# Routing a tile two steps later in a pipelined attention loop, and another order of the weighted values

## The diff under test

The turning and routing of a tile's kept rows move from step `i - 5` to `i - 7` on PE and ACT, `gamma`, `beta` and `add_norm` from `i - 5` to `i - 6` on POOL, and the loop has one step more. `norm2` on DVE goes behind `subtract`; on ACT `rescale` goes to the end of the step and `norm` ahead of `rows_turned`. The turned rows get columns of their own in `wb`, and the waits follow. In `weigh`, the outer loop is now over the two halves of the heads.

```diff
-LAST = 6
+LAST = 7
...
                     early(stat, i)
-                    run(norm2, i - 5)
                     early(aggr, i)
                     run(scale, i - 4)
                     early(eps, i)
                     run(largest, i - 3)
                     run(subtract, i - 3)
+                    run(norm2, i - 5)
                     run(rotate, i - 2)
...
                     if L == 0:
-                        run(gamma, i - 5)
-                        run(beta, i - 5)
+                        run(gamma, i - 6)
+                        run(beta, i - 6)
...
                     if L == 0:
-                        run(add_norm, i - 5)
+                        run(add_norm, i - 6)
...
-                    A.activation(xT[s], wb[:, 0:2 * W], ACT.Copy).then_inc(te, 1)
+                    A.activation(xT[s], wb[:, D:D + 2 * W], ACT.Copy).then_inc(te, 1)
...
                     run(probs0, i - 4)
                     run(probs1, i - 4)
+                    run(qk_turned, i - 3)
+                    run(norm, i - 1)
+                    run(rows_turned, i - 7)
+                    run(values, i - 2)
+                    run(out_turned, i - 4)
+                    run(logits_out, i - 7)
+                    run(expo, i - 3)
+                    run(turned, i - 1)
                     if L == 0:
                         run(rescale, i - 5)
-                    run(qk_turned, i - 3)
-                    run(rows_turned, i - 5)
-                    run(norm, i - 1)
-                    run(values, i - 2)
-                    run(out_turned, i - 4)
-                    run(logits_out, i - 5)
-                    run(expo, i - 3)
-                    run(turned, i - 1)
...
-                    for hd in range(HH):
-                        for f in range(2):
+                    for f in range(2):
+                        for hd in range(HH):
                             p0 = hd * 128 + f * HALF
...
                 def project_out(t):
                     s = t % 2
                     pe.wait_ge(oed, of(t))
-                    if t >= 1:
-                        pe.wait_ge(lge, of(t - 1))
+                    if t >= 3:
+                        pe.wait_ge(lge, of(t - 3))
...
                 def turn_kept(t):
                     pe.wait_ge(ready, of(t))
+                    pe.wait_ge(h_out, min(t + 3, NT))
+                    if t >= 1:
+                        pe.wait_ge(lge, of(t - 1))
                     for c in range(2):
-                        mm = T.transpose(wb[:, c * W:(c + 1) * W], keep_row(t)[:, c * 128:(c + 1) * 128],
+                        mm = T.transpose(wb[:, D + c * W:D + (c + 1) * W], keep_row(t)[:, c * 128:(c + 1) * 128],
...
-                    run(turn_kept, i - 5)
+                    run(turn_kept, i - 7)
                     run(turn_out, i - 4)
                     run(queries, i - 2)
-                    run(route_rows, i - 5)
+                    run(route_rows, i - 7)
```

## The computation

```python
h = tok(x)                                            # 32 x 37 x 256
h = h + attn0(layernorm(h))                           # rope, causal softmax, Wo
x1 = layernorm(h)                                     # first norm of the block
xn = layernorm(x1) * ln_gamma + ln_beta               # second norm, rescaled: the "kept" rows
logits = clip(xn @ router_w.T, -1e4, 1e4)             # 8 experts, top 2 of a softmax
h = h + x1 + sum_e expert_e(xn * dense_gate[:, e])
...
h = h + attn1(layernorm(h)) + bo                      # layer 1: same attention, window 128 > 37
y = layernorm(h)                                      # kept rows of layer 1, no rescaling
scores = sigmoid(y @ Wr)                              # router of layer 1
```

## Baseline

| | |
|---|---|
| median of 3 runs (lowest to highest) | 585.87 us (585.14 to 586.22) |
| the profiled execution: its own time, its span | 587.77 us, 586.0 us |
| PE busy, share of the span | 485.9 us, 83% |
| DVE, ACT, POOL busy | 278.7, 218.7, 209.1 us |
| mean granted TensorE clock | 0.866 |
| attention loop of layer 0, from its first full steps to its last logits | about 68.7 to 202.4 us |
| attention loop of layer 1, likewise | about 414 to 510 us |

### One profiled run, no edit

One profiled execution on the slowest core, in us unless ns is written; L12 is line 12 of the kernel. 1 busy time (PEld: TensorE's weight loads), 2 busy tenths in 40 slices (PEclk: granted clock), 3 DMA queues, 4 the chain that ended last, 5 costly groups with the idle time before them and its releaser, 6 DMA issues.

```text
span 586.0 us, 11227 instructions
## 1 busy us (share of the span) xinstructions
PE 485.9 (83%) x3840; PEld 289.3 (49%) x3841; DVE 278.7 (48%) x805; ACT 218.7 (37%) x482; POOL 209.1 (36%) x335
## 2 busy tenths in 40 slices
PE   6498978888897315999999999447999998699996
PEld 5384655655565212444443444224667675445554
DVE  0213555554455385333344433134888776174443
ACT  0003544444444102343334433125556654244441
POOL 0201233333234202333333333144444331078885
PEclk9699987777777556999999999858999998589999
DMA  4359910000000020111111111122400000000000
GB/s 166 92 180 416 416 47 10 12 13 11 8 9 10 16 72 27 29 46 45 36 36 45 36 46 32 38 69 66 120 9 2 3 2 0 1 5 21 16 23 22
DMA packets 15202, 33.01 MB, mean 56 GB/s; under 512 B 4057, under 2 KB 9160, under 8 KB 14007
## 3 DMA queue, kind: packets, MB, share of 16 engines
q1 hardware_dynamic: 13046, 26.64, 13.0%
q0 software_dynamic: 2112, 5.79, 3.3%
HBM read 27.07 MB, written 5.36 MB: 55 GB/s over the span
## 4 chain that ended last, share of the span: by engine, by line
PE 68%; issue 11%; POOL 7%; DVE 5%; SPq 3%; DMA 3%; ACT 2%; POOLq 0%; DVEq 0%; ACTq 0%
PE psum L1388 20%; PE psum L723 11%; PE psum L1417 10%; PE psum L313 4%; PE psum L763 3%; PE psum L1397 3%; SPq L258 3%; PE psum L822 3%; PE psum L804 2%; PE psum L774 2%; PE psum L1378 2%; POOL work L550 2%; DMA work<-expert_outputs 1%; PE psum L829 1%; PE psum L742 1%
## 5 line engine op out<-in xcount | busy, mean ns | idle before, releaser
L1388 PE MATMUL psum<-w_gu,work 128*64 (+1 forms) x264 | 130.0, 618 | 3.3 <-ACT work L1199 2.1
L1388 PE MATMUL psum<-work 128*64 128x512 f32 x176 | 85.9, 612 | 0.0
L723 PE MATMUL psum<-wqkv_sb,work 128*111 128x256 f32 (+1 forms) x176 | 82.6, 603 | 0.9 <-ACT work L618 0.9
L1388 PEld LDWEIGHTS psum<-w_gu,work 128*64 128x64 f32 (+1 forms) x264 | 37.8, 155 | 53.3 <-issue 49.0
L1417 PE MATMUL psum<-w_dn,work 128*64 (+1 forms) x264 | 63.4, 383 | 0.8 <-ACT work L1224 0.8
L550 POOL TENSOR_TENSOR work<-work 111x512 f32<-111x512 f32 x22 | 28.2, 1284 | 98.4 <-DVE work L430 87.6
L1224 ACT ACTIVATE work<-psum 128x512 f32<-128x512 f32 (+1 forms) x33 | 19.1, 578 | 98.5 <-PE psum L1397 98.5
L1163 POOL DMA_INDIRECT expert_outputs<-work,dst_u x22 | 27.7, 1259 | 70.7 <-DVE work L1271 70.7
L1417 PEld LDWEIGHTS psum<-w_dn,work 128*64 128x64 f32 (+1 forms) x264 | 37.1, 150 | 17.0 <-issue 4.9
L313 PE MATMUL psum<-w_gu 128*111 128x256 f32 x132 | 33.6, 423 | 13.4 <-DVE h L293 8.4
L723 PEld LDWEIGHTS psum<-wqkv_sb,work 128*111 128x111 f32 x176 | 33.3, 211 | 21.8 <-issue 17.1
(11 more groups left out here) (167 smaller groups left out, 907.3 us busy)
## 6 DMA issues: line engine op xcount, KB each, us to landing
w_gu<-gate_up SPq DMA_DIRECT2D x9, 1024.0 KB, 16.0
w_dn<-down SPq DMA_DIRECT2D x9, 512.0 KB, 17.2
w_gu<-patches SPq DMA_DIRECT2D x11, 333.0 KB, 3.0
work<-expert_outputs SPq DMA_DIRECT2D x10, 222.0 KB
wqkv_sb<-wqkv SPq DMA_DIRECT2D x2, 768.0 KB, 5.7
expert_inputs<-work SPq DMA_DIRECT2D x11, 111.0 KB
out<-work SPq DMA_DIRECT2D x10, 111.0 KB
w_gu<-tok_w SPq DMA_DIRECT2D x2, 384.0 KB, 3.7
```

The source lines that it names most:

```text
L723: mm = T.matmul(b_[0:W, 0:w_], xnT[s][:, c * W:(c + 1) * W], wqkv_sb[:, c, o:o + w_], start=c == 0, stop=c == 1)
L1388: mm = T.matmul(b_[r0:r0 + HR, :], xT[s][:, c * R + r0:c * R + r0 + HR], w_, start=c == 0, stop=c == 1)
```

## On the chip

The edit saved 3.3% of the run time.

The changed kernel takes 566.21 us (median of 4 runs, 564.50 to 567.87) against 585.5 us before (median of 4 runs as well): a ratio of 0.967, 95% interval 0.9634 to 0.9706. It is 19.3 us faster; 558 us with a range of 551 to 572 had been forecast. The profiled execution took 567.87 us, with a span of 566.1 us. In one of the experiments (the fifth), the runs of before that stood beside it spread from 576.07 to 590.83 us and only the two lowest count in its ratio, whose interval is therefore wide.

The account below looks back on a forecast made before the run. The prediction took PE to bound the attention loop in both layers, at a lower clock in layer 0. Gains of 29 and 2 us, less 3 in layer 1 and 0 to 1 for drain, net about -27.5: 558 us, 551 to 572.

Parts of the forecast that it names:

- PE's idling in layer 0's steps and the clock that it costs: Layer 0's attention loop: PE idles 1.23 us ahead of the scores, then the clock drops to half, every step.
- one gap: Layer 0, ahead of the scores: rescale waits 0.87 us, runs 0.60, the copy stands behind it; PE idles 1.23 us.
- slack for the kept rows: Layer 0's routing: after the change the kept rows have a step or more of slack before PE turns them.
- The gain in layer 0: Layer 0's loop: 7 steps from 13.46 to 9.3 us give 29 us, the next step or two 2 more.
- the delayed rotation: VectorE in layer 0: norm2 behind the subtraction delays the rotation by about 1 us, which was expected to fit.
- the other order of the weighted values: Weighted values on PE: halves no longer overlap, 0.28 us more per tile; layer 1 loses 11 x 0.28 = 3 us.
- the longer drain: The end of the loop: the longer drain may cost 0 to 1 us.
- a slower end: Layer 0: a wait on the delayed rotation keeps the clock falling, 6 us of slower weighted values remain: 592 us; slower 0.08.

Follow-up runs that it names:

- the fifth: Rescale put directly behind the copy of turned queries and keys on ScalarE, nothing else, in the kernel before: 575.17 us, ratio 0.9932 (0.9831 to 1.0032).

## Review

### Why the prediction was right, and 8 us too low

**The main cause, as forecast, is PE's idling in layer 0's steps and the clock that it costs.** Before, a step of layer 0 took 13.6 us at a mean granted clock of 0.75; with the change it takes 9.53 at 1.00. Of the 13.6 us PE was busy for 11.72 and idle for 1.88. A step of layer 1, with the same number of matrix products at the full clock, had 8.65 and 0.35, so the lower clock cost about 3.1 us a step and the waits themselves about 1.5. That idling, and not the rest of the edit, carries the time: the kernel before, with nothing changed but useless products on PE in the 1.23 us ahead of the scores, held the clock at 1.00 and took 568.88 us, 17.1 less than 585.95, with more work.

**The forecast named one gap; there were two waits, and the change removes both.** It held the wait of the scores behind ScalarE's rescale responsible for the drop of the clock in every step. The second wait is that for the kept rows, the normalised rows that PE turns for the router. Both stand in the kernel before, in a step of layer 0 (L763 are the scores, L829 turns the kept rows):

```profile
141.22 1.66 PE L763 MATMUL psum<-work 32*37 32x74 f32 x48 [1.23 <-ACT work L637]
143.18 0.63 PE L829 MATMUL psum<-ident_sb,work 111*128 111x111 f32 x2 [0.30 <-POOL work L569]
```

Four kernels in which the weighted values keep their old order, the two halves of the heads in turns, tell the waits apart:

- With both waits (before) the time is 585.95 us, in steps of 13.6.
- With the scores' wait alone, rescale and norm2 back in front and the routing two steps later, it is 572.25. In the trace one of six steps with a wait of 1.24 us lost clock; the others took 10.1 to 10.3 us at 1.00.
- With only the wait for the kept rows, rescale behind the copy of turned queries and keys and the routing in its old step, steps of 11.05 us at 1.00 and of 12.72 at 0.87 take turns in the trace. The ten runs took 573.12 to 581.14 us and the runs of before beside them 576.07 to 590.83, so the trace shows the effect and its size is not settled.
- With neither wait it is 556.02, in steps of 9.00.

The wait for the kept rows looked small before, about 0.3 us, because the scores ahead of it were late and ran in part at half clock (1.66 us, against 1.28 at the full one). With the scores on time it was 1.98. It hangs on an order of work that rescale's place does not shorten: VectorE's epsilon for the next norm stands behind its scaling of the weighted values, GpSimd's root waits for that epsilon, and gamma and beta for the kept rows stand behind root. So the routing had to move as well as rescale. The forecast did count on slack for the kept rows, but gave it no part of the gain: by its reasoning rescale's move alone would have been enough. That the edit moved both is why the time came out.

**The gain in layer 0 was sized well.** Forecast: 31 us, from steps of 9.3. Measured: 29.0 us from the first output projection to the routing, in steps of 9.05 to 9.53, after 1.6 us that the last steps of the loop gave back.

**That the delayed rotation fits was right.** With norm2 between the subtraction and the rotation, PE is busy 9.18 of 9.53 us and idles no more than layer 1 did before (0.35 us).

**The terms that were too small are the price of the other order of the weighted values and that of the longer drain.** The forecast for the order was 0.28 us a tile, taken from the rate of the 256-column products (32 records of 51 columns at 43 ns each, 1.39 us, against 1.11 in turns). The measured price is 0.53: 1.64 against 1.11 us, 51 ns a record. Over layer 1 that is 11 x 0.53 = 5.8 us, not 3. Putting the values back in turns and leaving the rest of the change took 556.02 us, 10.2 less than the changed kernel.

The starts of the single records in the traces show what the rate missed. Half of the records have 64 weight columns and half have 37, and all stream the same 51 columns. One half after the other, those with 64 start 59 ns apart and those with 37 start 48 ns apart. In turns, those with 64 still start 59 ns apart, and those with 37 start in between. So in turns the second half adds little time of its own, and without that overlap the records with more weight columns cost more, though they stream no more.

The Trainium skill, "TensorE: Matmul & The Clock Gate", Part 3, says that products too small to fill the array can be given separate tiles of it and then run concurrently. This case agrees: the 32 records, of two halves that write to different partitions, take 35 ns each in turns and 51 one half after the other.

The drain, the steps at the end of a loop that work off the last tiles, was put at 0 to 1 us more and cost 4. In layer 0, from the last output projection to the routing, it went from 9.6 to 11.2 us; in layer 1, from the last output projection to the end of the last logits, from 6.8 to 9.2. After the last projection PE turns and routes three tiles, one after the other through ScalarE, where it had routed one.

Sum, by the traces: -30.6 us in layer 0's steps, +1.6 in its drain, +5.6 in layer 1's steps, +2.4 in its drain, and about +1.1 in the start and between the layers: -19.9, the difference of the spans (586.0 and 566.1). The forecast's sum was -27.5.

**The forecast of a slower end did not come true.** It had the clock still falling in layer 0, behind a wait on the rotation, at 592 us. The slower order of the values alone, in the kernel before, took 589.0 us (ratio 1.0048). That is 3.1 more, and less than the 6 us of layer 1, since in layer 0 it filled part of PE's wait.

Two things stay open, as no run tried them: why a record with more weight columns costs more, and what the moves of rescale and norm2 are worth one without the other in the changed kernel.

### What to carry to other kernels

Compare the granted clock of the same loop step in two places of a kernel: where it is lower, add up every wait of PE in the step, and price them at the clock they cost, not at their length. Here 1.5 us of waits a step came with 3.1 us of slower work. A wait that looks short can be hidden behind another; removing the longer one alone shows it, as here a wait of 0.30 us became one of 1.98. When an in-order step is shifted, price the reordered small products and the longer drain by rows of their own, for both give time back.

### What the runs showed that was not expected

- The clock fell after waits that are short against a step. Before the drop PE had idled 1.98 us in one piece in a step of 11 us (every other step fell), or 1.24 us (one of six fell). With 0.85 us of idling in a step none fell (the kernel with the useless products), and none with 0.35.
- 1.48 us of useless products a step made the kernel 17.1 us faster.
- The same small products took 1.11 or 1.64 us, by the order of the two halves alone, with nothing else changed in the work.
